# Adding the down product to x by accumulating DMAs, with four y buffers and a reordered end of the gated stage

**Profile.** The page is one execution under the profiler, slowest core; times in us unless marked ns, Lnnn a source line. Parts: engine busy times, 40 slices in busy tenths (PEclk is TensorE's granted clock), DMA queues, the critical chain, the costliest instruction groups (busy, mean ns, idle before and its releaser), DMA issues.

```text
span 286.4 us, 5328 instructions
## 1 busy us (share of the span) xinstructions
PE 251.2 (88%) x1858; PEld 173.9 (61%) x1858; DVE 228.4 (80%) x390; ACT 191.5 (67%) x341; POOL 116.8 (41%) x99
## 2 busy tenths in 40 slices
PE   4887989999999999885999999999939949868895
PEld 3767787879797977775554554433414413756774
DVE  3998998876858677896966463999997879999974
ACT  3357476798689874854466557999969962466620
POOL 3525251828993993111303802999022000022531
PEclk9999999999999999999999999999989979999999
DMA  7893101010100000000000000000039800002012
GB/s 246 243 376 127 40 0 39 0 37 0 37 1 0 1 0 0 3 0 2 0 2 0 0 0 0 3 0 0 0 73 202 166 0 2 0 0 76 37 73 110
DMA packets 9280, 13.58 MB, mean 47 GB/s; under 512 B 816, under 2 KB 5936, under 8 KB 9264
## 3 DMA queue, kind: packets, MB, share of 16 engines
q1 hardware_dynamic: 7856, 9.44, 9.9%
q0 software_dynamic: 864, 3.15, 5.6%
q10 hardware_dynamic: 544, 0.79, 0.7%
HBM read 8.13 MB, written 2.10 MB: 36 GB/s over the span
## 4 chain that ended last, share of the span: by engine, by line
PE 43%; DVE 34%; ACT 14%; issue 6%; DMA 1%; POOL 1%; DVEq 0%; ACTq 0%; POOLq 0%
PE bank L646 15%; PE s_ps L646 12%; ACT xqT L585 4%; DVE xqT L1272 4%; DVE g_sb L1245 4%; PE bank L664 4%; DVE row_max L1236 3%; PE s_ps L691 3%; ACT prob L458 3%; PE bank L719 3%; DVE uq L1231 2%; ACT w_in L589 2%; DVE xqT L1297 2%; DVE smax L1022 2%; DVE g_sb L1266 2%
## 5 line engine op out<-in xcount | busy, mean ns | idle before, releaser
L646 PE MATMUL s_ps<-xqT,w_in 128*128 128x512 f16 (+1 forms) x240 | 54.2, 379 | 1.5 <-ACT u_sb L574 1.4
L646 PEld LDWEIGHTS s_ps<-xqT,w_in 128*128 128x128 f16 (+1 forms) x240 | 22.9, 98 | 29.3 <-issue 3.4
L646 PE MATMUL s_ps<-wdT,u_sb 128*128 128x256 f16 x288 | 32.8, 273 | 6.7 <-DVE w_in L1309 5.4
L458 ACT ACTIVATE prob<-s_ps,neg_max 128x256 f32<-128x256 f32 x64 | 29.7, 490 | 8.2 <-DVE neg_max L1026 8.2
L646 PEld LDWEIGHTS s_ps<-wdT,u_sb 128*128 (+1 forms) x288 | 27.4, 98 | 12.3 <-issue 7.1
L294 POOL TENSOR_TENSOR prob<-prob,inv_sum 128x1024 f32<-128x1024 f32 x14 | 26.8, 1923 | 12.7 <-DVE inv_sum L1031 12.7
L641 PE MATMUL bank<-wdT,ident 128*128 128x512 f16 x112 | 28.2, 411 | 4.1 <-DVE row_max L1266 4.0
L388 POOL TENSOR_TENSOR x_all<-w_in,x_all 128x512 f32 x6 | 10.3, 1715 | 51.3 <-DVE w_in L1309 51.3
L363 POOL TENSOR_SCALAR gq<-g_sb,f_gate,ones 128x1024 int16<-128x1024 f32 x12 | 23.1, 1942 | 12.9 <-DVE f_gate L1218 12.9
L641 PEld LDWEIGHTS bank<-wdT,ident 128*128 128x128 f16 x112 | 11.6, 105 | 19.6 <-DVE row_max L1266 5.5
L314 POOL TENSOR_TENSOR w_nat<-w_nat,blk 128x1536 f32<-128x1536 f32 x6 | 16.7, 2790 | 8.7 <-DVE xq L1187 8.2
(11 more groups left out here) (177 smaller groups left out, 599.5 us busy)
## 6 DMA issues: line engine op xcount, KB each, us to landing
uq<-u_sb POOLq DMA_DIRECT2D x6, 512.0 KB, 7.8
ctx_sb<-in_ctx SPq DMA_DIRECT2D x8, 256.0 KB, 3.8
out_x<-x_all SPq DMA_DIRECT2D x8, 256.0 KB, 2.0
x_all<-in_x SPq DMA_DIRECT2D x1, 1024.0 KB, 10.1
w_nat<-in_L_ffn_w_gate SPq DMA_DIRECT2D x1, 768.0 KB, 11.8
w_nat<-in_L_ffn_w_up SPq DMA_DIRECT2D x1, 768.0 KB, 13.1
w_nat<-in_L_ffn_w_down SPq DMA_DIRECT2D x1, 768.0 KB, 12.2
wkv_sb<-in_L_xattn_Wkv ACTq DMA_DIRECT2D x1, 512.0 KB, 4.4
```

The costliest lines, as they stand in the source:

```text
L458: last = act.activation(prob[:, qt, h, :], s_ps[qt][:, h, :], ACT.Exp, bias=neg_max[:, qt, h:h + 1], scale=SCALE, accum_out=psum_row[:, k: ...
L646: mm = pe.matmul(dst, w, r, start=start and n == 0, stop=n == len(pairs) - 1)
```

**Old kernel.**

- time, median of 3 runs: 288.86 us (288.38 to 289.17)
- the profiled execution: time 288.19 us, span 286.4 us
- granted TensorE clock, mean: 0.988 of full speed
- busy: PE, DVE, ACT, POOL: 251.2, 228.4, 191.5, 116.8 us
- busy in the stretch 251 to 275 us: PE, DVE, ACT, POOL: 18.59, 23.49, 13.29, 7.39 us
- software queue (issued by GpSimd): 3.15 MB, 5.6% of 16 engines' span

**Computes.**

```python
x = x + tanh(g_xattn) * xattn(layernorm(x), ctx)        # 4 heads of 64
h = act_qdq(layernorm(x))                                # [2048, 256]
up = act_qdq(h @ deq(w_up).T)                            # [2048, 768]
gate = act_qdq(h @ deq(w_gate).T)
sig = clip(round(sigmoid(gate) * 65536), 0, 65535) / 65536
gate = act_qdq(gate * sig)
o = act_qdq(gate * up)
out = x + tanh(g_ffn) * (o @ deq(w_down).T)              # [2048, 256]
```

**Modification.** Once the attention is done, the chunks 0 to 5 of x are stored to the output. GpSimd no longer adds y to `x_all`; it issues for each of these chunks a DMA that adds the y buffer to the output in memory, after the six stores have landed. There are four y buffers in place of two, in SBUF and in PSUM. The chunks 6 and 7 are added by VectorE and stored as before. In the gated stage the maximum of the last up tile and the up scale come ahead of the fifth gated product; between the maximum and the scale stands one half of the last sigmoid step, not both. The numbers of filler matmuls and what they wait for differ. While the product's maximum goes over the partitions, VectorE makes the sign bits of half of chunk 0, where it made those of the chunks 0 and 1. Chunk 2's high part is made by VectorE as chunk 1's was. The loops over chunks are unrolled, and each chunk is scaled down three chunks later, ahead of `low_product`, where it was two chunks later and behind it. The diff, cut:

```diff
-BUSY_UP, BUSY_GATED, BUSY_PRODUCT, BUSY_TILE, BUSY_DOWN = 10, 18, 46, 9, 20
+BUSY_UP, BUSY_GATED, BUSY_PRODUCT, BUSY_TILE, BUSY_DOWN = 10, 8, 52, 9, 20
...
-        y_pair = [a.bitcast(f32)[:, 0:TT * D].rearrange("p (t d) -> p t d", t=TT) for a in spare[0:2]]
+        y_pair = [a.bitcast(f32)[:, j * TT * D:(j + 1) * TT * D].rearrange("p (t d) -> p t d", t=TT) for a in spare[0:2] for j in range(2)]
...
-            with sp.Fori(0, LAST_C) as c:
-                sp.wait_ge(s["y_done"], 2 + c + 1)
-                sp.dma_start(out_view[:, bass.ds(c, 1), :], o_sb[:, bass.ds(c, 1), :]).then_inc(s["y_out"], 16)
+            sp.wait_ge(s["xmax_done"], B)
+            for c in range(LAST_C):
+                sp.dma_start(out_view[:, c, :], o_sb[:, c, :]).then_inc(s["x_stored"], 16)
             for c in range(LAST_C, B):
                 sp.wait_ge(s["y_last"], TT * (c - LAST_C + 1))
                 sp.dma_start(out_view[:, c, :], o_sb[:, c, :]).then_inc(s["y_out"], 16)
-            sp.wait_ge(s["y_out"], 16 * B)
+            sp.wait_ge(s["y_out"], 16 * (B - LAST_C))
+            for k in range(4):
+                sp.wait_ge(y_added[k], 16 * len(range(k, LAST_C, 4)))
...
-            with pool.Fori(0, LAST_C // 2) as i:
-                for k in range(2):
-                    c = 2 * i + k
-                    pool.wait_ge(s["o_scaled"], 1)
-                    pool.wait_ge(s["ys_done"], c + 1)
-                    rows_of = x_all[:, bass.ds(TT * c, TT), :]
-                    pool.tensor_tensor(rows_of, y_pair[k], rows_of, ALU.add).then_inc(s["y_done"], 1)
+            pool.wait_ge(s["x_stored"], 16 * LAST_C)
+            for c in range(LAST_C):
+                pool.wait_ge(s["ys_done"], c + 1)
+                pool.dma_start(out_view[:, c, :], y_pair[c % 4].rearrange("p t d -> p (t d)"), accum_op=ALU.add).then_inc(y_added[c % 4], 16)
...
-            with act.Fori(1, B // 2 - 1) as i:
-                for k in range(2):
-                    product_high(2 * i + k, k)
-                    product_int(2 * i + 2 + k, k)
-            for c in range(B - 2, B):
+            for c in range(FIRST_C, B):
+                if c + 1 < B:
+                    act.wait_ge(s["signed_done"], c)
+                    product_int(c + 1, (c + 1) % 2)
                 product_high(c, c % 2)
...
-            keep_busy(BUSY_GATED)
+            for done in (FT, FT + 1):
+                pe.wait_ge(s["h_done"], done)
+                keep_busy(BUSY_GATED)
...
+            def down(c):
+                if c:
                     pe.wait_ge(s["ol_done"], c + 1)
-                if not isinstance(c, int):
-                    pe.wait_ge(s["ys_done"], c - 1)
+                if c >= 4:
+                    pe.wait_ge(s["ys_done"], c - 3)
...
+            def sigmoid_steps(ft, halves=(0, 1)):
                 if ft >= 2:
                     dve.wait_ge(s["h_done"], ft + 1)
-                for half in range(2):
+                for half in halves:
                     dve.wait_ge(s["sig_done"], 2 * ft + half + 1)
                     dve.tensor_scalar(rq[ft % 2][:, half * HALF:(half + 1) * HALF], sig[half], SIG_STEPS, SIG_STEPS - 1.0, ALU.mult, ALU.min) \
                         .then_inc(s["rq_done"], 1)
-            for ft in range(FT):
+            def up_max(ft):
                 dve.wait_ge(s["up_done"], NC * (ft + 1))
-                done = dve.tensor_reduce(row_max[:, ft:ft + 1], u_sb[:, ft, :], AX.X, ALU.max, apply_absolute_value=True)
-                if ft < FT - 1:
-                    sigmoid_steps(ft)
-                else:
-                    then(done)
-                    scale_of(reduce_scaled(2, row_max[:, :], row_ux[:, :], top_in[:, 0, :], lambda: sigmoid_steps(FT - 1)), UFAC, SU, IU)
-                    dve.tensor_scalar(f_up[:, :], row_ux[:, :], IU, None, ALU.mult).then_inc(s["u_scaled"], 1)
+                return dve.tensor_reduce(row_max[:, ft:ft + 1], u_sb[:, ft, :], AX.X, ALU.max, apply_absolute_value=True)
+            def gated(ft):
                 dve.wait_ge(s["rq_done"], 2 * (ft + 1) + 2)
                 dve.wait_ge(s["gq_abs_done"], ft + 1)
                 dve.tensor_tensor_reduce(g_sb[:, ft, :], gq_abs[ft % 2], rq[ft % 2], 1.0, 0.0, ALU.mult, ALU.max, top_in[:, 1, ft:ft + 1]) \
                     .then_inc(s["h_done"], 1)
+            for ft in range(FT - 2):
+                up_max(ft)
+                sigmoid_steps(ft)
+                gated(ft)
+            up_max(FT - 2)
+            sigmoid_steps(FT - 2)
+            then(up_max(FT - 1))
+            scale_of(reduce_scaled(2, row_max[:, :], row_ux[:, :], top_in[:, 0, :], lambda: sigmoid_steps(FT - 1, (0,))), UFAC, SU, IU)
+            dve.tensor_scalar(f_up[:, :], row_ux[:, :], IU, None, ALU.mult).then_inc(s["u_scaled"], 1)
+            gated(FT - 2)
+            sigmoid_steps(FT - 1, (1,))
+            gated(FT - 1)
...
+            def first_half_bits(tt):
+                cols = slice(tt * P, (tt + 1) * P)
                 dve.wait_ge(s["u_sign_in"], 16 * FT)
-                sign_bits(0, 0)
+                dve.tensor_tensor(o_sign[0][:, :, cols], gq[:, :, cols], uq[:, :, cols], ALU.bitwise_xor).then_inc(s["x_first"], 1)
+            def first_half_sign(tt):
+                cols = slice(tt * P, (tt + 1) * P)
+                dve.wait_ge(s["x_first"], tt + 1)
+                dve.tensor_scalar(o_sign[0][:, :, cols], o_sign[0][:, :, cols], SIGN_BIT, ONE16, ALU.bitwise_and, ALU.bitwise_or) \
+                    .then_inc(s["sign_first"], 1)
             dve.wait_ge(s["o_done"], FT)
-            def first_two_sign_bits():
-                first_sign_bits()
-                sign_bits(1, 1)
-            scale_of(reduce_all(4, row_max[:, :], first_two_sign_bits), SHUQ, SO, IO)
+            scale_of(reduce_all(4, row_max[:, :], lambda: first_half_bits(0)), SHUQ, SO, IO)
...
+            def scale_down(c):
                 dve.wait_ge(s["down_ready"], TT * (c + 1))
-                dve.wait_ge(s["y_done"], c + 1)
-                dve.tensor_tensor(y_pair[k], y_ps[k], y_scale[:, :].unsqueeze(1).to_broadcast([P, TT, D]), ALU.mult).then_inc(s["ys_done"], 1)
-            def scale_down_last(c, k):
+                if c >= 4:
+                    dve.wait_ge(y_added[c % 4], 16)
+                dve.tensor_tensor(y_pair[c % 4], y_ps[c % 4], y_scale[:, :].unsqueeze(1).to_broadcast([P, TT, D]), ALU.mult).then_inc(s["ys_done"], 1)
+            def scale_down_last(c):
+                dve.wait_ge(y_added[c % 4], 16)
...
+            def all_by_vector(c):
+                signed(c, c % 2)
+                dve.wait_ge(s["signed_done"], c + 1)
+                dve.tensor_copy(o16[0][:, :, c * OC:(c + 1) * OC], o_sign[c % 2]).then_inc(s["oh_done"], 1)
+                low_product(c, c % 2)
             dve.wait_ge(s["o_scaled"], 1)
             dve.tensor_scalar(oq[0][:, :, 0:P], g_sb[:, :, 0:P], FO, None, ALU.mult).then_inc(s["oq_first"], 1)
-            sign(0, 0)
-            dve.wait_ge(s["sign_done"], 1)
+            first_half_sign(0)
             signed_first(0)
+            first_half_bits(1)
+            first_half_sign(1)
             signed_first(1)
+            for name in ("x_done", "sign_done", "signed_done", "oh_done", "ol_done"):
+                dve.sem_inc(s[name], 1)
+            sign_bits(1, 1)
             sign(1, 1)
-            for name in ("signed_done", "oh_done", "ol_done"):
-                dve.sem_inc(s[name], 1)
-            def next_sign(c, k):
-                dve.wait_ge(s["ol_done"], c - 1)
-                sign_bits(c, k)
-                sign(c, k)
-            signed(1, 1)
-            dve.wait_ge(s["signed_done"], 2)
-            then(dve.tensor_copy(o16[0][:, :, OC:2 * OC], o_sign[1]))
-            dve.sem_inc(s["oh_done"], 1)
-            low_product(1, 1)
+            all_by_vector(1)
             dve.wait_ge(s["ol_first"], TT)
             sign_bits(2, 0)
             sign(2, 0)
-            def chunk(c, k, last=False):
-                signed(c, k)
-                if not last:
-                    next_sign(c + 1, 1 - k)
-                low_product(c, k)
-                scale_down(c - 2, k)
+            all_by_vector(2)
+            def next_sign(c):
+                dve.wait_ge(s["ol_done"], c - 1)
+                sign_bits(c, c % 2)
+                sign(c, c % 2)
+            next_sign(3)
             dve.wait_ge(s["rowd_done"], 1)
             dve.wait_ge(s["scale_done"], 2)
             dve.tensor_scalar(y_scale[:, :], y_row[:, :], SOT, None, ALU.mult).then_inc(s["scale_done"], 1)
             dve.wait_ge(s["scale_done"], 3)
-            with dve.Fori(1, B // 2 - 1) as i:
-                for k in range(2):
-                    chunk(2 * i + k, k)
-            chunk(B - 2, 0)
-            chunk(B - 1, 1, True)
-            scale_down_last(B - 2, 0)
-            scale_down_last(B - 1, 1)
+            for c in range(FIRST_C, B):
+                signed(c, c % 2)
+                if c + 1 < B:
+                    next_sign(c + 1)
```

(64 more changed lines are left out.)

**Predicted.** From the last up tile to the first down product a serial chain over VectorE, ScalarE and TensorE was taken to bound the kernel, then VectorE, after the change TensorE. Sum: 288.9 minus 6.0, about 283; predicted 283.0 us, range 281.3 to 285.5.

**Outcome.** Faster: a run takes 2.5% less time than it did.

| | before | after |
|---|---|---|
| time, median | 288.62 us (288.38 to 289.17) | 281.73 us (281.54 to 282.25) |
| ratio | | 0.9747, 95% interval 0.9704 to 0.9789 |
| span of the profiled execution | 286.4 us | 279.7 us |
| granted TensorE clock, mean | 0.988 | 0.988 |
| busy PE, DVE, ACT, POOL | 251.2, 228.4, 191.5, 116.8 us | 250.7, 224.4, 190.0, 111.7 us |

The kernel is 6.9 us faster; the two traces differ by 6.7. A few executions of several kernels here, of before too, are 2.2 to 3.2 us longer at a lower mean clock, and the profiled one of the kernel with the transfers alone is of these, so that its rows are compared only with each other.

The account below looks back on a forecast made before the run.

Parts of the forecast that it names:

- The last up maximum ahead of the fifth gated product: End of the gated stage: moving about 2.2 us of product and 0.6 us of sigmoid starts ScalarE's up tiles 2.6 us earlier.
- GpSimd's addition doubles the xor: Down loop: xor 2.03 us beside the addition, 0.91 without; VectorE's chunk falls from 4.87 to about 3.8 us, below TensorE's 4.1.
- Five chunks at 4.1 us from 256.3: End of the down loop: chunks at TensorE's pace end near 276.9 instead of 283.0, 6.1 us earlier.
- Only half of a sign-bit operation inside the product's maximum: Scale of the products: of 1.82 us of sign-bit work half an operation remains; 1.1 us gained, scale 3.7 us earlier in all.
- Chunk 0 could start 3.9 us earlier: Start of the down products: the first chunk could begin 3.9 us earlier, but its second half comes later on VectorE.
- The early stores of x: Stores of x to the output: they run where the queues are idle; no size given.
- The last accumulation lands near 281: Risk at the end: chunk 5's accumulation, issued near 273, lands 7.8 us later, near 281, beside an end of about 280.
- Transfers that serialise at 14 us or more each: Strongest way to a slower kernel: accumulating transfers queue on GpSimd, the last lands near 288, about 290 us in all.
- A low clock during the fillers: Risk: a low TensorE clock during the 52 filler matmuls could give back some 2 us.
- The silu scale: Gated stage: TensorE's shorter filler should remove about half of the 1.49 us wait; the order itself shortens nothing here.
- chunk 1's gain: Start of the down products: the second chunk starts only about 2.5 us earlier, with TensorE idle before it.
- the gap ahead of chunk 3: Start of the down products: TensorE has another gap of about 1.7 us before this chunk.

**Why the prediction was right.**

Forecast were 283.0 us, a gain of about 6; measured were 281.73 us, a gain of 6.9, inside the range of 281.3 to 285.5. The gain has two main causes of about equal size. The first is that the accumulating transfers take GpSimd's additions away from beside VectorE, which sets the pace of the down loop: put alone into the kernel before they brought 2.8 us (285.74), and with GpSimd adding again the changed kernel lost 3.9 us (285.65). The second is the order at the end of the gated stage, by which ScalarE's up tiles start 2.7 us earlier: with that order and its fillers alone put back the kernel took 284.86 us, 3.1 us more. Four buffers with the later scaling brought 1.9 us on top of the transfers (283.86). The reordered first chunks took back 1.3 us (without them 280.44).

- *The last up maximum ahead of the fifth gated product starts ScalarE's up tiles 2.6 us earlier, and the products after it, which end mostly by ScalarE, end 2.6 us earlier.* Measured 2.71 (215.04 to 212.33) and 2.70 (the last maximum, 238.65 to 235.95). ScalarE worked without a gap for 19.04 us behind that start in both kernels, and VectorE took up its last tile within 0.03 us. With the old order both moved back by 2.9 us, and so did the end.
- *GpSimd's addition doubles the xor that makes a chunk's sign bits; without it VectorE's chunk falls below TensorE's.* Measured 2.03 to 0.95 us, and 4.88 to 3.80 us a chunk. With GpSimd adding again in the new order, the wait moved to another operation, 2.02 us long, and a chunk took 4.86 us: what counts is which operation comes next when the addition has begun, and not the xor itself. The Trainium skill, "SBUF — State Buffer", section "Who interferes with whom", says that a VectorE instruction with two inputs in SBUF contends with a GpSimd instruction that reads SBUF, and that the second to issue blocks until the first is done. By that rule the delayed operation ends its own length after GpSimd's, and the trace agrees within 0.15 us: the addition ended at 258.21, the delayed operation at 259.02, 0.81 us later, and it is 0.95 us long by itself.
- *Five chunks at 4.1 us from 256.3 end near 276.9.* This term was mis-sized. 4.1 us is the busy time of a chunk that starts from rest; back to back chunks follow at 3.93 us. They began at 256.53 and ended at 276.35, where five times 4.1 would have ended at 277.03. That is 0.7 us of the miss of 1.3 in the sum; 0.3 is the time of the kernel before, 288.9 in the sum and 288.62 beside the changed kernel. Chunk 3 itself came 0.2 us later than forecast, which takes as much back. What is left is rounding and the 0.2 us by which the medians differ more than the traces.
- *Only half of a sign-bit operation inside the product's maximum, so the scale comes another 1.1 us earlier.* The scale did come earlier after the maximum, by 1.24 us (2.78 to 1.54), and by 3.94 us in all (241.43 to 237.49). But the credit is none: with the sign bits whole inside the maximum again the kernel took 281.78 us, the same. VectorE sets the pace up to chunk 3, so work moved behind the scale is still in the way. The forecast saw half of this, as it gave chunk 1 only 2.5 us (measured 2.1, 248.85 to 246.76) with gaps of TensorE after it; it did not say that the reordered start as a whole costs time. With the sign bits of both chunks in the maximum and chunk 2's high part on ScalarE, as before, the kernel took 280.44 us, 1.3 us less. There VectorE needs 19.26 us from the start of the maximum to the end of chunk 3's low part (236.04 to 255.30), in the changed kernel 20.53 (235.95 to 256.48). Of the 1.27 us between, 0.60 is chunk 2's high part, which the change gave to VectorE, and 0.3 was won by the sign bits in the maximum where these alone were put back. That the rest comes from operations cut in halves was not tried by itself.
- *Chunk 0 could start 3.9 us earlier.* Its low part was ready 4.1 us earlier (244.10 to 240.03), but TensorE's fillers ran until 240.6 and it started 3.5 us earlier. It cost nothing, as a gap of 2.0 us followed.
- *The early stores of x run where the queues are idle.* They were issued from 131.4 to 135.0 us, and the maximum of the third up tile, behind them, started at 192.45 us against 192.40 before.
- *The last accumulation lands near 281, beside the end.* It was issued at 272.20 and landed by 277.1 at the latest, as the landing took 3.7 to 4.9 us, not 7.8. The risk did not come true with four buffers. With two it did in small: in the kernel before with the transfers alone, the last chunk's scaling waited for a landing, which cost 0.7 us.
- *Transfers that serialise at 14 us or more each put the last landing near 288.* No landing took over 4.9 us, with issues 2.3 to 3.8 us apart, so they did not pile up. The figure of 288 fits a single landing of 14 us behind an issue near 273; six of 14 us in a row from 256 on would have ended near 340.
- *A low clock during the fillers may give back 2 us.* The granted clock was 0.50 from 213 to 218 us, lower than the 0.68 of before, and 0.98 from 218 to 239. It cost nothing: where only the sign bits behind this stage were changed, the clock was 1.00 in both stretches, and the product's maximum followed the last up maximum by 27.66 us, with the low clock by 27.67. The silu scale, which comes through TensorE, did move, by 0.4 us, but ScalarE's chain was the longer path.

Some luck was in it: chunk 3 started within 0.2 us of the forecast although the steps to it were off both ways, the scale 0.2 us earlier than forecast, chunk 1's gain 0.4 us smaller, the gap ahead of chunk 3 0.15 us shorter.

**What to carry to other kernels.**

Where GpSimd and VectorE both read SBUF in one loop, count the time of GpSimd's instruction as VectorE's too (here an addition of 1.8 to 1.9 us made VectorE's chunk 1.1 us longer); a transfer that adds in memory takes it off VectorE, and it needs enough buffers to cover its landing, here 3.7 to 4.9 us from the issue, where a chunk takes 3.93. Take a maximum over the whole tensor ahead of work that does not feed it, when the longest chain starts behind its scale. Moving work behind a reduction is a gain only if the engine that does it is not the one that sets the pace there: look at where the second and third chunk start, not the first. For a chain of chunks take the distance of two starts that follow without a gap as the price, and not the busy time of one.

**What the runs showed of the hardware.**

- A transfer of 256 KB that adds into the output in memory landed in 3.7 to 4.9 us, median 4.0. Plain stores of the same size had a median of 2.0 us in the kernel before; the six early ones of the changed kernel, issued close together, landed in 2.2 to 3.8 us. The adding transfer's issue held GpSimd for 0.87 us, against 0.53 us for a plain transfer of 512 KB.
- These issues did not lengthen VectorE's operations: beside the issue at 256.23 (0.90 us) the operation at 256.39 took 0.95 us, as without it.
- GpSimd's addition was shorter when VectorE had less to do beside it: 1.90 us in the loop, 1.27 us at 274.32 in the same kernel.
- 36 matmuls of 256 columns take 4.10 us from rest and 3.93 us back to back at the full clock. The difference of 0.17 us a chunk stands in rows whose ends are modelled.
- The granted clock fell to 0.50 of full speed, the lower level of 1.2 GHz, between 213 and 218 us after two gaps of TensorE of 2.2 and 1.0 us with short bursts of fillers between them; the kernel before showed 0.68 there after one gap of 4.4 us. Eight fillers took 3.59 us in that stretch of the changed kernel and 1.90 us where the clock was 1.00. The gaps alone do not tell which it will be: with the same code up to there and gaps of 2.2 and 1.7 us, the run with the sign bits whole in the maximum showed 1.00.
